# A graph layer with experts: router logits out of the linear stage, and the linear stage behind two tiles of the second quad

### Which function is being tuned?

```python
# x (6250, 256) float32; 100000 edges src, dst sorted by dst; 8 experts, F = 1024
h    = layernorm(x)
agg  = segment_sum(h[src], dst) / max(deg, 1)
z    = concatenate([h, agg], -1) @ gnn_w                # (512, 256)
x1   = x + z / norm(z, axis=-1) + gnn_b
l    = layernorm(x1)
p    = softmax(l @ gate_w + gate_b)                     # 8 logits
e    = argmax(p)
pos  = running count of the expert among the rows so far
y    = (relu(l @ w1[e] + b1[e]) @ w2[e] + b2[e]) * p[e]  if pos < capacity else 0
out  = x1 + nan_to_num(y)
```

### What was edited?

The gate's weights are multiplied into the linear stage's weights at the start (TensorE transposes and small matmuls, VectorE copies), so that the linear stage has 272 columns instead of 256: the 256 of z, 8 of z times the gate, and 8 of h times the gate. VectorE puts the logits together from these, with the scales of the two normalisations. The activation that wrote the normalised new row, its two transposes, their copy and the gate's matmuls go. The linear stage's two halves move from behind the last tile of the first quad and the first tile of the second to behind the first and third tile of the second quad. At the start ScalarE copies the dst columns behind the second group of rows instead of ahead of the first.

```diff
         gw_sb = sb("gw_sb", [P, 2 * KD, GW], FP32)            # GW = D + 2 * EX, was D
 # ScalarE, start
-            for m, to in enumerate((src_t, dst_t)):
+            def edge_columns(m, to):
                 for h, ps in enumerate((ps_a, ps_t)):
                     act.wait_ge(edges_t, 2 * m + h + 1)
                     act.activation(...).then_inc(edges_copied, 1)
-            act.wait_ge(edges_t, 5)
-            act.activation(b1_t[:, :], ps_a[:, 0, 0:EX * JF], ACT.Copy).then_inc(edges_copied, 1)
+            edge_columns(0, src_t)
             for g in range(NG):
...
                 last.then_inc(xn_act, 1)
+                if g == 1:
+                    edge_columns(1, dst_t)
+                    act.wait_ge(edges_t, 5)
+                    act.activation(b1_t[:, :], ps_a[:, 0, 0:EX * JF], ACT.Copy).then_inc(edges_copied, 1)
 # ScalarE, next_row, trip and late_trip
-                act.wait_ge(stat2_ready, t + 1)
-                act.activation(xl[:, :], row[:, 0:D], ACT.Identity, scale=row[:, C_RSTD:C_RSTD + 1],
-                               bias=row[:, C_OFF:C_OFF + 1]).then_inc(xl_ready, 1)
-                act.wait_ge(xl_ps, t + 1)
-                act.activation(cat_t[:, 0:KD, :], ps_a[:, 0:KD, :], ACT.Copy).then_inc(xlt_ready, 1)
+                act.wait_ge(ring_free, t * QS * TQ + 2 * TQ)       # trip alone
                 gather_rows(t, 1)
 # TensorE, start, behind the transpose of b1
+            pe.wait_ge(const_in, 16 * 4)
+            for k in range(KD):
+                for j in range(2 * KD):
+                    pe.transpose((ps_y, ps_q[0])[k][:, j * P:(j + 1) * P], gw_sb[:, j, k * P:(k + 1) * P], ident[:, :])
+            for k in range(KD):
+                last = pe.transpose(ps_q[1][:, k * P:(k + 1) * P], gb_sb[:, k * P:(k + 1) * P], ident[:, :])
+            last.then_inc(gate_ps, 1)
             pe.wait_ge(qblocks, 1)
...
+            pe.wait_ge(gate_t, 1)
+            for j, left in enumerate([[t[:, j * P:(j + 1) * P] for t in gw_t] for j in range(2 * KD)]
+                                     + [[gb_t[:, k * P:(k + 1) * P] for k in range(KD)], [ones_f[:, :]] * KD]):
+                for k in range(KD):
+                    last = pe.matmul(ps_t[:, 4, j * EX:(j + 1) * EX], left[k], gw_sb[:, k, D + EX:GW],
+                                     start=(k == 0), stop=(k == KD - 1), skip_group_check=True)
+            last.then_inc(gate_ps, 1)
 # TensorE, trips
-                        last_ = pe.matmul(ps_a[:, 0:KD, :], cat_t[:, k, :], gw_sb[:, k, :],
+                        last_ = pe.matmul(z_gate, cat_t[:, k, :], gw_sb[:, k, :],
-                plan = [[steps((prev, gate), (up_half, load_expert)),
+                plan = [[steps((up_half, load_expert)),
                          steps((node, cat_transposes)),
                          steps((up_half, xc_transposes)),
-                         steps((node, linear, 0))],
-                        [steps((node, linear, 1)),
+                         steps()],
+                        [steps((node, linear, 0)),
                          steps((prev, counts)),
-                         steps(),
+                         steps((node, linear, 1)),
                          steps((up_half, up, 0), (down_half, down, (0, 1, 2, 3)))],
...
-                         steps((node, xl_transposes))]]
+                         steps()]]
 # VectorE, start: gate_columns behind quad_windows (g == 1), gate_consts behind quad_table (g == 3)
+            def gate_columns():
+                dve.wait_ge(gate_ps, 1)
+                dve.tensor_copy(gw_t[0], ps_y[:, :])
+                dve.tensor_copy(gw_t[1], ps_q[0][:, :])
+                dve.tensor_copy(gb_t, ps_q[1][:, 0:D]).then_inc(gate_t, 1)
+            def gate_consts():
+                dve.wait_ge(gate_ps, 2)
+                dve.tensor_copy(gw_sb[:, :, D:D + EX],
+                                ps_t[:, 4, 0:2 * KD * EX].rearrange("p (k e) -> p k e", e=EX))
+                dve.tensor_copy(gate_c[:, :], ps_t[:, 4, 2 * KD * EX:2 * (KD + 1) * EX])
 # VectorE, new_row (s0, s1, s4), normalise_row (s1) and route (s0); prepare_node: sm 20 = 1 / rstd1
+                    dve.scalar_tensor_tensor(out=g8[:, 2, :], in0=z[:, D + EX:GW], scalar=sm[:, 20:21],
+                                             in1=gate_c[:, 0:EX], op0=ALU.mult, op1=ALU.add)
+                    dve.scalar_tensor_tensor(out=g8[:, 2, :], in0=z[:, D:D + EX], scalar=sm[:, 6:7],
+                                             in1=g8[:, 2, :], op0=ALU.mult, op1=ALU.add)
+                    dve.scalar_tensor_tensor(out=sm[:, 26:27], in0=off1[:, ds(known, 1)], scalar=sm[:, 20:21],
+                                             in1=sm[:, 8:9], op0=ALU.mult, op1=ALU.add)
+                    dve.scalar_tensor_tensor(out=g8[:, 2, :], in0=gate_c[:, EX:2 * EX], scalar=sm[:, 26:27],
+                                             in1=g8[:, 2, :], op0=ALU.mult, op1=ALU.subtract)
-                    dve.wait_ge(logit_ps, t + 1)
-                    dve.scalar_tensor_tensor(out=g8[:, 0, :], in0=ps_b[:, D + 2 * EX:D + 3 * EX], scalar=-1.0,
+                    dve.scalar_tensor_tensor(out=g8[:, 0, :], in0=g8[:, 2, :], scalar=row[:, C_RSTD:C_RSTD + 1],
                                              in1=gateb_sb[:, :], op0=ALU.mult, op1=ALU.subtract)
```

More of the change, by code:

```diff
@@ L45 @@
 AW = D + 1
+GW = D + 2 * EX
 TRIPS = NQ // QS
@@ L51 @@
 NSLOTS = 2 * TRIPS + EX * CH + 6
+CODES = NSLOTS - LATE + 2
 RV = EX + 1
@@ L89, in gnn_moe_layer @@
         lane = sb("lane", [P, P], BF16)
-        block0 = sb("block0", [P, NB], FP32)
         node_id = sb("node_id", [P, NB], FP32)
@@ L97, in gnn_moe_layer @@
         rstd1 = sb("rstd1", [P, NB], FP32)
-        gw_sb = sb("gw_sb", [P, 2 * KD, D], FP32)
+        gw_sb = sb("gw_sb", [P, 2 * KD, GW], FP32)
         gb_sb = sb("gb_sb", [P, D], FP32)
-        gatew_sb = sb("gatew_sb", [P, KD, EX], FP32)
+        gate_c = sb("gate_c", [P, 2 * EX], FP32)
         gateb_sb = sb("gateb_sb", [P, EX], FP32)
@@ L106, in gnn_moe_layer @@
         valid = sb("valid", [P, TABW], FP32)
-        ctab = sb("ctab", [1, NSLOTS, 2], I16)
+        ctab = sb("ctab", [1, CODES, 2], I16)
         ends = sb("ends", [1, 3], I16)
@@ L167, in gnn_moe_layer @@
         one_row = carve(w2_flat, at + 10 * QE + 48 + 8 * TABW, P)[0:1, :]
+        at += 12 * QE
+        gw_t = [carve(w2_flat, at + k * 2 * D, 2 * D) for k in range(KD)]
+        gb_t = carve(w2_flat, at + 2 * KD * D, D)
+        ones_f = carve(w2_flat, at + 2 * KD * D + D, P)
         ps_q = [pb(f"ps_q{i}", [P, 512]) for i in range(2)]
@@ L220, in gnn_moe_layer @@
         valid_ps = sem("valid_ps")
+        gate_ps = sem("gate_ps")
+        gate_t = sem("gate_t")
         valid_ready = sem("valid_ready")
@@ L230, in gnn_moe_layer @@
         var2_ready = sem("var2_ready")
-        stat2_ready = sem("stat2_ready")
         deg_ready = sem("deg_ready")
         ln2_ready = sem("ln2_ready")
[L234 to L237, removed]
         logit_ready = sem("logit_ready")
@@ L470, in _ @@
             pool.memset(half3[:, :], 1.5)
+            pool.memset(ones_f[:, :], 1.0)
+            pool.memset(gw_sb[:, KD:2 * KD, D + EX:GW], 0.0)
+            pool.memset(g8[:, :, :], 0.0)
             pool.memset(ring[:, :, D:AW], 1.0).then_inc(pool_step, 1)
@@ L495, in _ @@
             pool.iota(lane[:, :], [[1, P]], base=0, channel_multiplier=0, allow_small_or_imprecise_dtypes=True)
-            pool.iota(block0[:, :], [[P, NB]], base=0, channel_multiplier=0, allow_small_or_imprecise_dtypes=True)
             pool.iota(node_id[:, :], [[P, NB]], base=0, channel_multiplier=1, allow_small_or_imprecise_dtypes=True)
@@ L509, in _ @@
                                (gateb_sb[:, :], gate_b.rearrange("(a n) -> a n", a=1).to_broadcast((P, EX))),
-                               (gw_sb[:, :, :], gnn_w.rearrange("(k p) n -> p k n", p=P)),
-                               (gatew_sb[:, :, :], gate_w.rearrange("(k p) n -> p k n", p=P))):
+                               (gw_sb[:, :, 0:D], gnn_w.rearrange("(k p) n -> p k n", p=P)),
+                               (gw_sb[:, 0:KD, D + EX:GW], gate_w.rearrange("(k p) n -> p k n", p=P))):
                 pool.dma_start(view, dram).then_inc(const_in, 16)
@@ L791, in next_row @@
                 rsqrt_start(sm[:, 12:13], sm[:, 9:10], sm[:, 11:12], eps_t[:, :]).then_inc(ln2_ready, 1)
-                act.wait_ge(stat2_ready, t + 1)
-                act.activation(xl[:, :], row[:, 0:D], ACT.Identity, scale=row[:, C_RSTD:C_RSTD + 1],
-                               bias=row[:, C_OFF:C_OFF + 1]).then_inc(xl_ready, 1)
             def trip(t, up=None, next_known=None):
-                act.wait_ge(xl_ps, t + 1)
-                act.activation(cat_t[:, 0:KD, :], ps_a[:, 0:KD, :], ACT.Copy).then_inc(xlt_ready, 1)
+                act.wait_ge(ring_free, t * QS * TQ + 2 * TQ)
                 gather_rows(t, 1)
@@ L852, in _ @@
             pe.sem_inc(ring_free, 2 * TQ)
-            pe.sem_inc(xl_ps, 1)
```

(39 more changed lines are left out.)

### What does the profiler show before the change?

One profiled execution on the slowest core, in us unless ns is written; L12 is line 12 of the kernel. 1 busy time (PEld: TensorE's weight loads), 2 busy tenths in 40 slices (PEclk: granted clock), 3 DMA queues, 4 the chain that ended last, 5 costly groups with the idle time before them and its releaser, 6 DMA issues.

```text
span 1302.0 us, 22771 instructions
## 1 busy us (share of the span) xinstructions
PE 949.6 (73%) x3895; PEld 627.1 (48%) x3896; DVE 665.3 (51%) x2774; ACT 481.5 (37%) x1500; POOL 876.0 (67%) x942
## 2 busy tenths in 40 slices
PE   0157776777777777877787878787778777767884
PEld 0035454545545554555455545555555545444553
DVE  8734343455555555555555555555555555444433
ACT  1712222333343334333433343334333433345442
POOL 6057777777777777777777777777777777644200
PEclk9997787889999999999999999999999999979998
DMA  8567978744444444444443444344434443433111
GB/s 247 192 196 219 277 232 272 224 122 128 133 126 127 124 136 121 125 121 134 115 126 116 132 117 127 112 134 118 131 109 134 116 131 110 122 99 105 44 42 36
DMA packets 107270, 180.24 MB, mean 138 GB/s; under 512 B 19980, under 2 KB 77505, under 8 KB 107249
## 3 DMA queue, kind: packets, MB, share of 16 engines
q0 software_dynamic: 43184, 112.04, 30.2%
q1 hardware_dynamic: 64064, 68.01, 17.3%
HBM read 149.47 MB, written 35.60 MB: 142 GB/s over the span
## 4 chain that ended last, share of the span: by engine, by line
DMA 49%; PE 23%; issue 13%; DVE 5%; POOL 3%; ACT 3%; DVEq 2%; POOLq 1%; SPq 0%; ACTq 0%
DMA ring<-xn_d,idx 44%; PE ps_q L915 15%; PE ps_h L963 3%; DMA b_b<-in_L_ffn_b 2%; POOL ring L550 2%; DMA out<-ys 2%; PE ps_a L951 1%; PE ps_a L938 1%; PE ps_b L994 1%; ACT w_sb L673 1%; DVEq L1309 1%; DVE acc L1195 1%; PE ps_y L980 1%; DVEq L1284 1%; DVE w_sb L1164 0%
## 5 line engine op out<-in xcount | busy, mean ns | idle before, releaser
L550 POOL DMA_INDIRECT ring<-xn_d,idx x784 | 758.0, 967 | 279.6 <-issue 157.3
L915 PE MATMUL ps_q<-ring,sel 128*128 128x257 f32 x1568 | 533.3, 436 | 229.5 <-DMA ring<-xn_d,idx 219.7
L915 PEld LDWEIGHTS ps_q<-ring,sel 128*128 128x128 f32 x1568 | 267.9, 201 | 415.0 <-DMA ring<-xn_d,idx 319.3
L1228 DVE SCALAR_TENSOR_TENSOR acc<-ps_q,mask,acc 128x257 f32 x245 | 118.8, 485 | 393.5 <-PE ps_q L919 291.2
L1218 DVE SCALAR_TENSOR_TENSOR sel<-lane,block,dst_t 128x512 f32<-128x512 bf16 x197 | 147.3, 748 | 11.2 <-issue 11.1
L951 PE MATMUL ps_a<-gw_sb,cat_t 128*128 128x256 f32 x416 | 119.5, 414 | 8.2 <-ACT cat_t L726 8.2
L980 PE MATMUL ps_y<-w_sb,hid_t 128*128 x496 | 120.3, 388 | 6.7 <-ACT hid_t L785 6.7
L963 PE MATMUL ps_h<-w_sb,hid_t 128*128 x204 | 103.9, 633 | 6.3 <-ACT hid_t L731 6.3
L980 PEld LDWEIGHTS ps_y<-w_sb,hid_t 128*128 128x128 f32 x496 | 90.0, 190 | 24.0 <-issue 9.3
L951 PEld LDWEIGHTS ps_a<-gw_sb,cat_t 128*128 128x128 f32 x416 | 81.0, 206 | 26.1 <-ACT cat_t L726 9.1
L564 POOL DMA_INDIRECT disp_d<-sent,slot x53 | 54.7, 1033 | 44.5 <-DVEq L1309 29.3
(11 more groups left out here) (222 smaller groups left out, 1199.3 us busy)
## 6 DMA issues: line engine op xcount, KB each, us to landing
w_sb<-in_L_ffn_w SPq DMA_DIRECT2D x32, 512.0 KB
ring<-xn_d,idx POOLq DMA_INDIRECT x784
disp_d<-hid SPq DMA_DIRECT2D x8, 1040.0 KB, 7.8
xb<-in_x SPq DMA_DIRECT2D x51, 128.0 KB
out<-row SPq DMA_DIRECT2D x51, 128.0 KB
xn_d<-w_sb SPq DMA_DIRECT2D x6, 896.0 KB
w_sb<-in_x SPq DMA_DIRECT2D x5, 896.0 KB, 13.2
ys<-disp_d SPq DMA_DIRECT2D x32, 130.0 KB
```

The source lines that it names most:

```text
L550: pool.indirect_dma_start(ring[:, (k % 2) * TQ + j, 0:D], None, xn_d[:, :], bass.IndirectOffsetOnAxis(ap=idx[:, k * TQ + j:k * TQ + j + 1] ...
L915: mm = pe.matmul(ps[:, 0:AW], sel[:, k % 2, j, :], ring[:, (k % 2) * TQ + j, 0:AW], start=(j == 0), stop=(j == TQ - 1), skip_group_check=True)
L1228: dve.scalar_tensor_tensor(out=to, in0=sums[:, 0:AW], scalar=mask[:, part, ds(first, 1)], in1=to, op0=ALU.mult, op1=ALU.add)
```

### How long did it take before?

| | before |
|---|---|
| median of 3 runs | 1301.19 us |
| the profiled execution's own time | 1303.9 us |
| its span | 1302.0 us |
| TensorE matmul, busy | 949.6 us (73%) |
| GpSimd, busy | 876.0 us (67%) |
| VectorE, busy | 665.3 us (51%) |
| ScalarE, busy | 481.5 us (37%) |
| 784 gathers (L550), busy, mean | 758.0 us, 967 ns |
| granted TensorE clock, mean | 0.953 |
| chain that ended last | DMA 49%, PE 23%, issue 13%, DVE 5% |

### What happened to the run time?

Change in run time: +2.4%.

The changed kernel takes 1331.97 us (median of 9 runs, 1330.56 to 1341.73) against 1302.37 us for the kernel before on the same chip (10 runs): the ratio is 1.0236, with a 95% interval of 1.0214 to 1.0258. It is slower by 2.4%, some 30 us.

The account below looks back on a forecast made before the run. GpSimd's back-to-back gathers were taken to set the pace from 240 to about 1,138 us. The sum was 1301.2 + 0.3 (start) - 1 (tail) - 1 (first nine trips) = 1299.5 us, between 1294.5 and 1303.5 us.

Parts of the forecast that it names:

- I count zero there: Trips from 240 to about 1,138 us: GpSimd's gathers set the pace, the change alters none, so 0 us.
- the ring has room for a later linear stage: Same trips: the linear stage comes some 2.5 us later, which the ring was to absorb at no cost.
- The start: Before the first gather: earlier normalising, but new transposes and copies put the second rstd near 41.4 us; 0.3 us lost.
- The first nine trips: Trips where gathers stand behind weight loads: may return another 1 us.
- The tail: End of the kernel: normalised row, transposes and gate leave the chain, down products and bias load still hold; 1 us won.
- The way named for the other side: Start: new work delays the last store of normalised rows by 5 us, never regained, 1305 us; slower was given 0.11.

### Why was the prediction wrong?

**The main cause.** GpSimd issues gathers back to back through the paired trips (0.95 us and 0.30 us behind each), so whatever lengthens a gather lengthens the kernel. A gather that starts while VectorE builds a selection matrix (which rows of a tile go to which node) from two SBUF operands is held up until that instruction is done, and ends 0.82 us after it: in one profiled execution 77 gathers and dispatches were stretched in the paired trips, by 28.1 us, against 4 and 0.9 us before, and these trips became 26.8 us longer. With one of the two operands read from PSUM, and nothing else changed, no gather was stretched under a selection and the kernel took 1.0050 times the time before instead of 1.0236: 24 of some 30 us came back, though VectorE was as late as ever. The Trainium skill says as much in "SBUF — State Buffer", section "Who interferes with whom": "A DVE instruction with two SBUF inputs contends with a GpSimd instruction that reads SBUF". The traces agree: of 77 gathers of the changed kernel that started under a selection between 280 and 1160 us, 66 were stretched and the other 11 started in its last 0.16 us; with one operand in PSUM none of 72 was stretched.

**Why the selections fell on gather starts.** VectorE ran late, for two reasons. The change gave it more instructions and moved its code, and its loop over pairs of trips was then fetched anew at each of 19 jumps back: 114 packets on the instruction queue instead of 19, and 6 us in which VectorE stood still and waited for nothing that the profile names. Forty instructions that are never executed, placed ahead of the loop, brought the packets back to 19 and the ratio to 1.0139. A round has 105 executed instructions of VectorE with them as without (95 before the change), so the loop's greater length alone doesn't bring the fetches; where the code lies does. The Trainium skill, "Runtime: NRT & Kernel Launch", section "Instruction fetch mechanics", says that a taken branch to code outside a two-block window has to wait for a fetch. The packets agree with that; where the blocks' borders lie in this program no run here shows. The second reason is the place of the linear stage, two tiles later, with the row's norm and the last turns of a trip behind it: with the linear stage back at its old places alone the ratio was 1.0121, and with both undone 1.0044.

**The step that failed** is "I count zero there", said of the trips that still have gathers. I argued that these trips, from 240 to 1,138 us, are paced by GpSimd, that no wait of GpSimd exceeds 0.3 us, and that the change alters no gather. The first two hold: from 300 us on GpSimd is still never seen waiting for more than 0.3 us for a gather. The third took the duration of a gather as fixed. It depends on what VectorE does when the gather starts, and the change, which I read as work taken from TensorE and ScalarE, moved VectorE's instructions in time. The term put at zero measured 26.8 us (840.3 to 867.1 us from the first to the last pair). That the ring has room for a later linear stage was true and beside the point.

**The start.** ScalarE now begins its normalising some 5 us earlier. I expected that to be given back to ten new transposes and three copies of VectorE, with the second group's 1/std (rstd) near 41.4 us and 0.3 us lost. The rows of the changed kernel (start us, us):

```profile
29.40 6.00 ACT L678 ACTIVATE w_sb<-w_sb,off,rstd 128x256 f32<-128x256 f32 x12 [1.31 <-DVE off L1200]
...
36.47 0.34 PE L873 MATMUL ps_a<-ident,w_sb 64*128 64x64 f32 x1 [2.97 <-ACT dst_t L670]
...
40.70 0.16 DVE L1192 SCALAR_TENSOR_TENSOR w_sb<-w_sb 128x14 f32<-128x14 f32 x1
```

The transpose behind the edge copy started at 36.47 us, as forecast (36.7), and the copies stood ahead of the rstd as forecast, but they were done 0.7 us sooner: the rstd came at 40.70 us (41.13 before), the first gather 0.4 us earlier. The mechanism was right, the sign of this small term was not.

**The first nine trips.** I hoped for 1 us won; they became 6.3 us longer. Some gathers land late there (TensorE waits 4.37 us for one below), and the linear stage's second half now stands behind that stall instead of ahead of it. TensorE's timeline in one of them (the gather's matmul, the linear stage, the next matmul) and GpSimd's, which waits for the slots:

```profile
131.38 1.23 PE L934 MATMUL ps_q<-ring,sel 128*128 128x257 f32 x2 [4.37 <-DMA ring<-xn_d,idx]
...
133.64 2.02 PE L970 MATMUL ps_a<-gw_sb,cat_t 128*128 128x272 f32 x4
135.45 1.06 PE L934 MATMUL ps_q<-ring,sel 128*128 128x257 f32 x2
```

```profile
133.39 0.96 POOL L554 DMA_INDIRECT ring<-xn_d,idx  x1 [1.18 <-PE ps_q L934]
...
137.32 1.35 POOL L554 DMA_INDIRECT ring<-xn_d,idx  x1 [1.54 <-PE ps_q L934]
```

In the three kernels with the linear stage at its old places these trips took 205.2 to 206.3 us, against 209.0 us before. With it in its new places they took 215.3 us in the changed kernel, 214.8 us with the selection's operand in PSUM, but 209.8 us with only the code moved. So the place costs time there, and how much is open, since moved code alone took away 5.5 us. In the kernel with the operand in PSUM these trips were the only part that was longer than before, by 5.8 us.

**The tail.** I counted 1 us won, since the steps from the scaled row to the logits go; the profiled tail was 1.9 us longer. The gain came: from the second late trip's linear stage to the third's it was 18.89 us, against 20.39 us before, and 18.5 to 18.7 us in the other five kernels. It was lost elsewhere, most of it in the third late trip's linear stage, which now ran at the lower of TensorE's two clock levels: the granted clock over it was 0.50, against 1.00 before, behind idle times of TensorE of 1.93 and 2.40 us, against one of 1.76 us before. The chain there (start us, us, what), first before, then after:

```profile
1185.08 1.99 PE ps_a L951 x8
```

```profile
1212.17 4.41 DMA b_b<-in_L_ffn_b
...
1217.28 0.31 ACT cat_t L733
...
1217.64 4.00 PE ps_a L970 x8
```

That is 2.0 us. Another 1.0 us went between the linear stages of the first two late trips. Over the seven kernels the tail took 180.0 to 185.9 us, and no run took its causes apart.

**The way named for the other side**, the start's new work delaying the last store of rows by 5 us, for 1305 us in all, did not come about; the slowdown came from a place that the sum had at zero.

**The clock as a rival.** The mean granted clock fell from 0.953 to 0.859, and half-speed linear stages (2.02 us a half instead of 1.08 us) stand in the paired trips. That goes with the lateness and doesn't carry the time: with the operand in PSUM the mean clock was 0.870 and the paired trips took 838.1 us, less than before the change.

What stays open: the selection's constant offset was not tried apart from the rest (the selection went from 748 to 689 ns a time). It isn't needed for the collision, which the kernel before also shows where a selection falls on a gather's start. With the code moved and the linear stage at its old places, 32 gathers and dispatches were still stretched, by 7.0 us against 0.9 us before; whether VectorE's longer work brings these selections late, no run shows. The operand in PSUM was not tried in the kernel before, where other instructions with two SBUF operands cost some 6 us.

### What carries over to other kernels?

Where one engine issues back to back and sets the pace, its instruction's duration is a quantity to be watched like a wait: compare the mean ns of the pacing group before and after, and look at what other engines run when a longer one starts. Here an instruction of VectorE with two SBUF operands cost nothing beside GpSimd's gathers only while no gather started under it, save in its last 0.16 us; one operand in PSUM made its place indifferent. When code is added to a loop, compare the packets of the instruction queue and look for idle time put down to nothing at the jump back; forty unexecuted instructions ahead of the loop were enough to undo it here.

### What did the runs show of the hardware that was not expected?

- Unexecuted code changed the time: forty instructions in a body that is never entered brought the instruction queue from 114 packets to 19 and the ratio from 1.0236 to 1.0139.
- The gather is held up only at its start: a gather that starts under a selection ends 0.82 us after it, one already running when the selection begins takes its usual time (0.946 us, 140 of them in the kernel before). In the kernel with only the code moved, four gathers that started less than 0.04 us behind a selection also took 0.95 us, and it was the selection that took 0.73 to 0.76 us instead of 0.69 us: which of the two is held up goes by a few hundredths of a microsecond.
- Other VectorE instructions with two SBUF operands do the same: in the kernel before, 34 of 36 gathers and dispatches that started under two of them were stretched, and none of 112 under an add with one operand in PSUM.
- A selection with one operand in PSUM takes as long as with both in SBUF (688 and 689 ns in the mean).
